# GpSimd takes the input's share of a feed-forward quantiser's scaling and rounding

### Which function is being tuned?

```python
def fp4_quant_dequant(x):
    xb = x.reshape(shape[:-1] + (shape[-1] // 16, 16))
    scale = jnp.maximum(jnp.max(jnp.abs(xb), axis=-1, keepdims=True) / 6.0, 1e-12)
    xn = xb / scale
    idx = jnp.searchsorted(_MID, jnp.abs(xn))
    return (_GRID[idx] * jnp.sign(xn) * scale).reshape(shape)

def fp4_linear(x, w):
    return jnp.einsum('bsk,nk->bsn', fp4_quant_dequant(x), fp4_quant_dequant(w))

h = silu(fp4_linear(x, w_gate)) * fp4_linear(x, w_up)   # inner width 704
x = x + fp4_linear(h, w_down)                            # x was layer-normalised before
```

### Which lines change?

GpSimd now does four of the input's steps for its 256 columns: the scaling (`v`), the floor of the magnitude into a new tile `step`, the addition and the subtraction. VectorE does the scaling and the two rounding passes for the 704 columns of the inner layer alone; its maxima and inverses still cover all 960. The semaphores for `v` and for the rounded values are split in two. GpSimd's product for `hq` comes after the whole of the input's chain.

```diff
@@ VectorE, measure(s)
-                e.tensor_tensor(by_block(v[:, k, lo:hi]), by_block(src[:, k, lo:hi]),
-                                inv[:, k, blocks].unsqueeze(2).to_broadcast([P, (hi - lo) // QB, QB]), ALU.mult
-                                ).then_inc(v_ready, 1)
+                e.tensor_tensor(by_block(v[:, k, 0:FI]), by_block(src[:, k, 0:FI]),
+                                inv[:, k, 0:FI // QB].unsqueeze(2).to_broadcast([P, FI // QB, QB]), ALU.mult
+                                ).then_inc(vh_ready, 1)
@@ VectorE, round_off(s)
-                e.scalar_tensor_tensor(out=v[:, k, lo:hi], in0=binade[:, k, lo:hi], scalar=FLOOR, in1=v[:, k, lo:hi],
-                                       op0=ALU.max, op1=ALU.add).then_inc(added, 1)
+                e.scalar_tensor_tensor(out=v[:, k, 0:FI], in0=binade[:, k, 0:FI], scalar=FLOOR, in1=v[:, k, 0:FI],
+                                       op0=ALU.max, op1=ALU.add).then_inc(h_added, 1)
...
@@ GpSimd, finish(s)
-                e.wait_ge(scale_ready, n)
-                e.wait_ge(r_ready, n)
                 if is_tile(s + LEAD):
...
+                    t, x = s + LEAD, slice(FI, WIDE)
+                    per_block = [P, D // QB, QB]
+                    e.wait_ge(chain, 3 * n)
+                    if t >= 2:
+                        e.wait_ge(xq_ready, t - 1)
+                    e.tensor_tensor(by_block(v[:, k, x]), by_block(src[:, k, x]),
+                                    inv[:, k, FI // QB:].unsqueeze(2).to_broadcast(per_block), ALU.mult
+                                    ).then_inc(vx_ready, 1)
+                    e.wait_ge(binade_ready, n)
+                    e.tensor_scalar(step[:], binade[:, k, x], FLOOR, None, ALU.max).then_inc(x_added, 1)
+                    e.wait_ge(x_added, 2 * t + 1)
+                    e.tensor_tensor(v[:, k, x], step[:], v[:, k, x], ALU.add).then_inc(x_added, 1)
+                    e.wait_ge(x_added, 2 * t + 2)
+                    e.tensor_tensor(v[:, k, x], step[:], v[:, k, x], ALU.subtract).then_inc(rx_ready, 1)
+                    e.wait_ge(rx_ready, t + 1)
+                    e.wait_ge(scale_ready, n)
...
+                    e.tensor_tensor(by_block(xq[:, k, :]), by_block(v[:, k, x]),
+                                    scale[:, k, FI // QB:].unsqueeze(2).to_broadcast(per_block), ALU.mult
                                     ).then_inc(xq_ready, 1)
                 if is_tile(s):
+                    e.wait_ge(scale_ready, n)
+                    e.wait_ge(rh_ready, s + 1)
...
@@ ScalarE, magnitude(s): waits for both parts
-                e.wait_ge(v_ready, nth(s))
...
+                if is_tile(s):
+                    e.wait_ge(vh_ready, s + 1)
+                if is_tile(s + LEAD):
+                    e.wait_ge(vx_ready, s + LEAD + 1)
```

More of the change, by code:

```diff
@@ L1908, in fp4_feed_forward @@
         xqT, hqT = sb("xqT", [P, 2, 2, KC, P], F32R), sb("hqT", [P, 2, 2, FIC, P], F32R)
+        step = sb("step", [P, D])
         act, o = sb("act", [P, 2, FI]), sb("o", [P, 2, D])
@@ L1911, in fp4_feed_forward @@
         xt, ht, yp = pb("xt", [P, BLK]), pb("ht", [P, 2, BLK]), pb("yp", [P, BLK])
-        xn_ready, hid_ready, chain, v_ready, binade_ready, added, r_ready, scale_ready = (sem(s) for s in (
-            "xn_ready", "hid_ready", "chain", "v_ready", "binade_ready", "added", "r_ready", "scale_ready"))
+        xn_ready, hid_ready, chain, vh_ready, vx_ready, binade_ready, h_added, x_added, rh_ready, rx_ready, scale_ready = (
+            sem(s) for s in ("xn_ready", "hid_ready", "chain", "vh_ready", "vx_ready", "binade_ready", "h_added",
+                             "x_added", "rh_ready", "rx_ready", "scale_ready"))
         xq_ready, hq_ready, xt_ready, x_high, x_low, ht_ready, h_high, h_low = (sem(s) for s in (
@@ L1947, in normalise @@
                 s = t - LEAD
-                if nth(s - 2) > 0:
-                    e.wait_ge(v_ready, nth(s - 2))
+                if t >= 2:
+                    e.wait_ge(vx_ready, t - 1)
                 e.activation(src[:, s % 2, FI:WIDE], X[:, t, :], ACT.Identity, bias=shift[:, t:t + 1],
@@ L1974, in magnitude @@
                 lo, hi = part(s)
-                e.wait_ge(v_ready, nth(s))
-                if nth(s - 2) > 0:
-                    e.wait_ge(r_ready, nth(s - 2))
+                if is_tile(s):
+                    e.wait_ge(vh_ready, s + 1)
+                if is_tile(s + LEAD):
+                    e.wait_ge(vx_ready, s + LEAD + 1)
+                if is_tile(s - 2):
+                    e.wait_ge(rh_ready, s - 1)
+                if is_tile(s + LEAD - 2):
+                    e.wait_ge(rx_ready, s + LEAD - 1)
                 e.activation(binade[:, s % 2, lo:hi], v[:, s % 2, lo:hi], ACT.Abs, scale=HALF_STEP
@@ L2008, in hidden @@
                 e.wait_ge(up_ready, t + 1)
-                if nth(t - 2) > 0:
-                    e.wait_ge(v_ready, nth(t - 2))
+                if t >= 2:
+                    e.wait_ge(vh_ready, t - 1)
                 e.tensor_tensor(src[:, t % 2, 0:FI].rearrange("p (a f) -> p a f", a=2), up[:, :, 0:HALF],
@@ L2025, in measure @@
                 e.wait_ge(chain, 3 * n - 2)
+                if is_tile(s + LEAD - 2):
+                    e.wait_ge(vx_ready, s + LEAD - 1)
                 e.tensor_scalar(inv[:, k, blocks], amax[:, k, blocks], 1.0 / 6.0 / TIE_DOWN, 1e-12, ALU.mult, ALU.max
@@ L2029, in measure @@
                 e.reciprocal(inv[:, k, blocks], inv[:, k, blocks]).then_inc(chain, 1)
+                if not is_tile(s):
+                    return
                 e.wait_ge(chain, 3 * n)
@@ L2032, in measure @@
                     e.wait_ge(hq_ready, s - 1)
-                if is_tile(s - 2 + LEAD):
-                    e.wait_ge(xq_ready, s - 1 + LEAD)
-                e.tensor_tensor(by_block(v[:, k, lo:hi]), by_block(src[:, k, lo:hi]),
-                                inv[:, k, blocks].unsqueeze(2).to_broadcast([P, (hi - lo) // QB, QB]), ALU.mult
-                                ).then_inc(v_ready, 1)
+                e.tensor_tensor(by_block(v[:, k, 0:FI]), by_block(src[:, k, 0:FI]),
+                                inv[:, k, 0:FI // QB].unsqueeze(2).to_broadcast([P, FI // QB, QB]), ALU.mult
+                                ).then_inc(vh_ready, 1)
             def x_rest(t):
@@ L2049, in round_off @@
             def round_off(s):
-                k, (lo, hi), n = s % 2, part(s), nth(s)
+                k, n = s % 2, nth(s)
                 e.wait_ge(binade_ready, n)
-                e.scalar_tensor_tensor(out=v[:, k, lo:hi], in0=binade[:, k, lo:hi], scalar=FLOOR, in1=v[:, k, lo:hi],
-                                       op0=ALU.max, op1=ALU.add).then_inc(added, 1)
-                e.wait_ge(added, n)
-                e.scalar_tensor_tensor(out=v[:, k, lo:hi], in0=binade[:, k, lo:hi], scalar=FLOOR, in1=v[:, k, lo:hi],
-                                       op0=ALU.max, op1=ALU.subtract).then_inc(r_ready, 1)
+                e.scalar_tensor_tensor(out=v[:, k, 0:FI], in0=binade[:, k, 0:FI], scalar=FLOOR, in1=v[:, k, 0:FI],
+                                       op0=ALU.max, op1=ALU.add).then_inc(h_added, 1)
+                e.wait_ge(h_added, s + 1)
+                e.scalar_tensor_tensor(out=v[:, k, 0:FI], in0=binade[:, k, 0:FI], scalar=FLOOR, in1=v[:, k, 0:FI],
+                                       op0=ALU.max, op1=ALU.subtract).then_inc(rh_ready, 1)
             for s in STEPS:
@@ L2067, in _ @@
                     h_rest(s - 1)
-                if has_chain(s):
+                if is_tile(s):
                     round_off(s)
@@ L2080, in finish @@
                                 ).then_inc(scale_ready, 1)
-                e.wait_ge(scale_ready, n)
-                e.wait_ge(r_ready, n)
                 if is_tile(s + LEAD):
[L2084 to L2087, removed]
+                    t, x = s + LEAD, slice(FI, WIDE)
+                    per_block = [P, D // QB, QB]
+                    e.wait_ge(chain, 3 * n)
+                    if t >= 2:
+                        e.wait_ge(xq_ready, t - 1)
[10 more added lines that the diff above has]
+                    e.wait_ge(scale_ready, n)
+                    if t >= 2:
+                        e.wait_ge(xt_ready, t - 1)
+                    e.tensor_tensor(by_block(xq[:, k, :]), by_block(v[:, k, x]),
+                                    scale[:, k, FI // QB:].unsqueeze(2).to_broadcast(per_block), ALU.mult
                                     ).then_inc(xq_ready, 1)
                 if is_tile(s):
+                    e.wait_ge(scale_ready, n)
+                    e.wait_ge(rh_ready, s + 1)
                     if is_tile(s - 2):
```

### Where does the old version spend its time?

How to read it: one execution, slowest core, us unless ns; L and a number is a source line. 1 busy time by engine, 2 the same in 40 slices (tenths; PEclk the granted TensorE clock), 3 DMA queues, 4 the chain that set the end, 5 groups by cost and what they waited for, 6 DMA issues and landing times. The chain is left out here.

```text
span 1509.3 us, 26701 instructions
## 1 busy us (share of the span) xinstructions
PE 1260.0 (83%) x7248; PEld 926.0 (61%) x7249; DVE 984.7 (65%) x3809; ACT 715.0 (47%) x1321; POOL 529.5 (35%) x545
## 2 busy tenths in 40 slices
PE   4657699996923899999999922599999959999998
PEld 3333355553923788888888812245555448999996
DVE  3357588863568455555555433788888269999995
ACT  1535488885303333233323324288888744444442
POOL 4324244531023355445544422214343402332231
PEclk8867899999557899999999965589999979999998
DMA  6774544300562233333333259534351000000000
GB/s 215 135 143 156 120 103 116 88 28 11 202 240 65 36 49 52 53 49 49 52 49 52 46 143 165 144 96 101 81 117 47 3 1 11 18 19 15 19 18 18
DMA packets 123151, 117.81 MB, mean 78 GB/s; under 512 B 25477, under 2 KB 112429, under 8 KB 123053
## 3 DMA queue, kind: packets, MB, share of 16 engines
q1 hardware_dynamic: 94692, 86.09, 19.8%
q0 software_dynamic: 13824, 18.88, 7.8%
q10 hardware_dynamic: 14536, 11.67, 5.3%
HBM read 78.42 MB, written 37.39 MB: 77 GB/s over the span
## 5 line engine op out<-in xcount | busy, mean ns | idle before, releaser
L1062 DVE CUSTOM_DVE_ANT_0 a_PS<-a_PS,a_raw 128x154 f32<-128x154 f32 x1024 | 291.9, 349 | 74.1 <-PE a_PS L774 71.8
L1029 ACT ACTIVATE a_E<-a_PS 128x512 f32<-128x512 f32 x320 | 188.8, 592 | 58.9 <-PE a_PS L813 36.8
L774 PEld LDWEIGHTS a_PS<-a_K,a_QS 96*128 96x128 bf16 x1024 | 84.1, 103 | 175.7 <-DVE a_rmax L1062 104.0
L774 PE MATMUL a_PS<-a_K,a_QS 96*128 96x154 bf16 x1024 | 143.3, 248 | 52.4 <-DVE a_rmax L1062 36.6
L1654 POOL DMA_INDIRECT acc_dram<-e_y,e_row_out x72 | 114.0, 1583 | 168.9 <-DVE e_y L1788 160.2
L1062 DVE DVE_READ_ACCUMULATOR2_ANT a_rmax<- 128x1 f32 x1024 | 143.8, 140 | 0.0
L1716 PE MATMUL e_yp<-m_W,e_hidT 128*128 x576 | 136.4, 380 | 0.8 <-ACT e_hidT L1751 0.8
L1716 PEld LDWEIGHTS e_yp<-m_W,e_hidT 128*128 128x128 f32 x576 | 103.8, 190 | 12.4 <-issue 1.2
L1697 PE MATMUL e_h<-e_W1high,e_xgT 128*128 x288 | 109.3, 420 | 1.0 <-DVE e_xgT L1774 1.0
L1697 PE MATMUL e_h<-e_W2high,e_xgT 128*128 x288 | 102.6, 397 | 6.8 <-DVE e_W2low L1768 6.8
L1751 ACT ACTIVATE e_hidT<-e_ht 128x512 f32<-128x512 f32 x72 | 43.1, 599 | 129.1 <-PE e_ht L1707 129.1
(11 more groups left out here) (270 smaller groups left out, 2986.9 us busy)
## 6 DMA issues: line engine op xcount, KB each, us to landing
a_QS<-query_parts SPq DMA_DIRECT2D x288, 64.0 KB, 2.4
query_parts<-a_parts SPq DMA_DIRECT2D x16, 768.0 KB, 5.8
a_QS<-query_parts ACTq DMA_DIRECT2D x24, 256.0 KB, 9.6
X<-in_x SPq DMA_DIRECT2D x4, 1024.0 KB, 11.5
W<-in_w1T SPq DMA_DIRECT2D x8, 512.0 KB, 7.6
xn_dram<-r_xn SPq DMA_DIRECT2D x8, 512.0 KB, 3.0
m_W<-in_w2T SPq DMA_DIRECT2D x8, 512.0 KB, 10.1
m_W<-in_w3T SPq DMA_DIRECT2D x8, 512.0 KB, 9.8
```

The costliest lines, as they stand in the source:

```text
L774: mm = e.matmul(S1[:, v % 2, i * SK:(i + 1) * SK], QS[0:ROWS, k, h, t * P:(t + 1) * P], K[0:ROWS, b % 2, h, :], start=(i == 0), stop=True, ...
L1029: e.activation(E[:, g % 2, j + 1, :], S2[:, G % 3, :], ACT.Exp).then_inc(exp_done, 1)
L1062: mx = e.tensor_tensor_reduce(s, s, M1[:, k, t, :], 1.0, -3e38, ALU.add, ALU.max, rmax[:, k, t, h:h + 1])
```

### What were the times without the change?

| what | value |
|---|---|
| time, median of 3 (lowest to highest) | 1507.45 us (1504.18 to 1508.1) |
| the profiled execution: time, span | 1511.08 us, 1509.3 us |
| 1300 to 1340 us of the span: busy PE, DVE, ACT, POOL | 39.93, 37.40, 17.50, 12.01 us |
| granted TensorE clock there | 1.00 |
| down product's first weight load, to the next tile's | 1304.33 to 1312.30 us |
| six transposes of the hidden tile (PE L2137), one step | 0.82 us |
| ScalarE's copy of them (L1970), one step | 0.82 us |
| VectorE's scaling and rounding passes on 960 columns (L2035, L2053, L2056), each | 1.16 us |

### What was expected?

TensorE paced tiles at 7.97 us, but GpSimd's chain with two collisions would take 9.2 us, 1.2 us over on 29 tiles, about 36 us, plus 1 us at the head. It forecast 1540 us, between 1505 and 1558.

### What happened to the run time?

Change in run time: +1.2%.

The changed kernel takes 1524.34 us (median of 6 runs, 1520.16 to 1527.86) against 1507.12 us before it (6 runs, 1503.64 to 1508.1). The ratio is 1.0118, with a 95% interval from 1.0093 to 1.0143: slower by 14 to 22 us. That is less than 2%, so by the 2% line that parts "same" from "slower" it counts as same.

A forecast was written before the change was run, and what follows sets the result against it.

The forecast's parts named there:

- GpSimd's ring: GpSimd's chain from one hidden product to the next: 6.75 us plus about 0.7 us handovers, 7.4 us, under TensorE's 7.97 us.
- the case of no change: Steady stage: both engines run side by side, GpSimd's 7.4 us stay under 7.97 us, time 1508 us; same had chance 0.28.
- VectorE's saving: Three quantiser passes on VectorE shorten from 1.16 to 0.88 us, 0.8 us a tile off VectorE, moving nothing by itself.
- TensorE is the pacemaker: Steady stage: one tile takes 7.97 us and TensorE sets that pace, short of nothing but 0.30 us.
- TensorE's one wait: The down product's weights wait 0.30 us on VectorE's remainder of the hidden layer, which itself had waited 0.28 us for ScalarE.
- the handovers: Handovers between the steps of GpSimd's chain in one tile, put at about 0.7 us.
- the two engines take turns: GpSimd's floor and add alternate with VectorE's two rounding passes: two more passes of 0.88 us, 9.2 us, about 36 us.
- the second collision: GpSimd's add beside VectorE's rounding: a further 0.88 us pass; two collisions give 9.2 us a tile, one gives 8.3 us.
- a possible third: A collision at the scaling itself, adding about 9 us to the 36 us.
- one rounding collision alone: One collision instead of two at GpSimd's floor and add: 8.3 us a tile and some 10 us in all.
- The head of the stage: The start of the stage, said to cost about 1 us more whether or not the engines collide.

### Why was the prediction right on the side and half right on the size?

The main cause is that GpSimd's ring became longer than TensorE's tile. The ring is the chain of waits that leads from one of GpSimd's products of the hidden layer to the next, once in every tile of 128 tokens: VectorE's reciprocal, GpSimd's scaling, ScalarE's magnitude, then GpSimd's floor pass, addition, subtraction and two products. The work moved onto GpSimd runs beside VectorE passes that read two inputs from SBUF. GpSimd's scaling and floor pass wait out most of one such pass each, and the ring takes 8.48 us, where TensorE needs 7.97. The kernel went from 1507.12 to 1524.34 us. With the first operand of VectorE's two rounding passes taken from PSUM in place of SBUF, GpSimd's floor pass fell from 1.55 to 0.86 us, the tile to 7.99 us, and the kernel took 1510.72 us.

The prediction said 1540 us, between 1505 and 1558. The kernel did become slower, but by 17 us and not by 33, and a ratio of 1.0118 is still "same" by the 2% line, to which the prediction gave 0.28; it gave 0.67 to "slower". A range that begins at 1505 us held the case of no change as well, so that the time fell inside says little.

1. That VectorE's saving gains nothing by itself was right. The prediction said that TensorE is the pacemaker, at 7.97 us a tile, and that VectorE's scaling and rounding, 1.16 us a pass before, are not in TensorE's one wait. In the changed kernel the passes are at 0.89 to 0.97 us. Where GpSimd was relieved of its subtraction alone, VectorE kept its three shorter passes, the tile was at 7.99 us, and the ratio to before was 1.0015 (0.9999 to 1.0031): no gain.

2. That GpSimd becomes a ring, which would fit if nothing collided, was right. The prediction gave it 7.4 us with no collision, and the trace gives the same: the floor pass lost 0.70 us and the addition 0.06, and of the scaling's 0.70 the ring felt 0.32, since the magnitude waited for it only that long after ScalarE's copy of the transposes had ended. Taken off the measured 8.48 us, this leaves an estimated 7.40. The terms were off in part, and made up for each other: the floor pass was put at 0.6 us and takes 0.85 alone, while the handovers were put at 0.7 us and come to about 0.4. The prediction led the ring from the hidden product through the transposes and ScalarE's copy (0.82 us each) to the magnitude. With the collision it leads through VectorE's reciprocal of 0.53 us and GpSimd's scaling of 1.32 us.

3. That the two engines take turns at the floor pass was right, and is shown: 0.85 us alone, 1.55 us beside VectorE's rounding, 0.86 us beside the same rounding with one operand in PSUM. That operand is also 32 bits wide and not 16, but the scaling, with all operands 32 bits wide, is lengthened as much (0.62 us alone, 1.32 beside VectorE's). The Trainium skill, SBUF — State Buffer (Who interferes with whom), says that a VectorE instruction with two SBUF inputs contends with a GpSimd instruction that reads SBUF, and these traces agree with it.

4. The step that failed is the size of the second collision. The prediction had GpSimd's floor and addition each wait out a whole rounding pass of 0.88 us, which made the ring 9.2 us, 36 us on 29 tiles and 1540 us for the kernel (its own terms, 1507, 36 and 1, make 1544). The floor pass lost 0.70 us, but the addition only 0.06. VectorE's second rounding pass did not wait for the floor pass to end: it began 0.68 us before that end, took 0.97 us in place of 0.89, and was nearly done when the addition began. A collision at the scaling, named in the prediction as a possible third with 9 us, did take place; its 0.32 us in the ring would be 9 us on 29 tiles. It costs nothing by itself: with the scaling alone on GpSimd the kernel took 1507.08 us, ratio 0.9998 (0.998 to 1.0017). It costs because the rounding's passes have used up the slack: with the rounding alone on GpSimd the kernel took 1519.05 us and 8.25 us a tile, 0.23 us less than with both. The prediction priced one rounding collision alone at 10 us; with the 9 for the scaling that would have been 1526 us, near what was measured, but it was not among its cases.

5. The head of the stage was put at 1 us; from the layer norm to the first down product it is 3.9 us longer. The input's chain of the first tiles has no VectorE pass with two SBUF inputs beside it, but GpSimd's passes there (0.62 to 0.85 us) are slower than VectorE's on the same 256 columns (0.42 us before). How much of the 3.9 us is these passes was not tried; the rest of the 15.2 us of difference is 28 tiles with 12.9 us more and an end that is 1.6 us shorter, and why the end is shorter stays open.

The rival that VectorE's pass on 60 values, held for 1.42 us until GpSimd's hidden product ended, sets the pace by itself fell: with that pass left out the kernel took 1514.86 us, 1.0058 of before (1.0035 to 1.008), at 8.19 us a tile, since VectorE's scaling then stood behind the same product for 1.51 us.

### What carries over to other kernels?

Work moved to an idle engine has to fit that engine's own ring, not only its busy time: 12 of 40 us busy looked like room for more than twice the work, but the ring, GpSimd's list with its waits on the other engines, has a length of its own, and once it is over the pacemaker's tile every pass on it counts. Passes of GpSimd that would run beside VectorE passes with two SBUF inputs are to be costed with part of the VectorE pass added (here 0.70 of 0.89 us where GpSimd's pass began just behind), or one operand is to be in PSUM. A lengthened pass then costs only what the next instruction waits for it: of the scaling's 0.70 us that was 0.32. When an engine's busy time does not fall though its work did, compare the mean time of its small passes before and after: waiting for the other engine hides there.

### What did the runs show of the hardware that was not expected?

- A VectorE pass with a single SBUF input can be held too: the multiply-and-maximum on 60 values took 0.19 us alone and 1.42 us beside GpSimd's product of 704 columns, begun 0.02 us earlier, and ended 0.05 us after it. A reciprocal of the same size beside the same product kept its 0.53 us, and the maxima (1.15 us) and the product out of PSUM (0.88 us) kept theirs beside other GpSimd passes. The Trainium skill's page on the SBUF (SBUF — State Buffer, Who interferes with whom) counts `tensor_scalar` among the operations that can take the shared pair of ports in a faster mode, and has whoever issues first hold it; the 1.42 us agree, though no run shows in which mode the pass ran.
- The waiting goes both ways, by who comes first: with the pass on 60 values left out, VectorE's scaling of 704 columns took 1.51 us in place of 0.89, as GpSimd's hidden product was under way when it began.
- It is not always for the whole instruction. VectorE's second rounding pass, with two SBUF inputs, ran while GpSimd's floor pass was still under way for 0.68 us and lost about 0.08 us; held to the floor pass's end, it would have ended 0.6 us later than it did. The same section of the Trainium skill says that whoever issues first has the shared ports for the whole instruction and the other is blocked; here the measurement decides, and the runs do not show why.
